# Attention: three banks for the first scores, one bank shared by projection, transposes, maxima and values

## What was changed

PSUM has eight banks, and the kernel uses all of them before and after. The bank that held the projection of query and key becomes a third bank of the ring of first scores. The projection is written into the bank `a_ma`, which also holds the transposed input and the transposed maxima (columns 0 to 255) and the values (columns 256 to 511). A score now waits for the maximum three scores back rather than two (with other distances at the first steps of an even window, as the ring is counted anew there). New waits keep the shared bank in order: the values wait for the low part of the next batch's projection, the projection waits for the copy of the maxima before it, and at the start the second transpose waits for the first low part.

```diff
-        ring = [own.enter_context(nc.psum_tensor(f"a_ring{i}", [P, 2, S], F32)) for i in range(2)]
+        ring = [own.enter_context(nc.psum_tensor(f"a_ring{i}", [P, 2, S], F32)) for i in range(3)]
...
-        qk = own.enter_context(nc.psum_tensor("a_qk", [P, 2, S], F32))
         ma = own.enter_context(nc.psum_tensor("a_ma", [P, 512], F32))
+        qk = ma[:, :].rearrange("p (k n) -> p k n", k=2)
...
+        APART = {(0, 0): 2, (0, 1): 2, (0, 2): 5}
+
+        def bank_of(k, par):
+
+            return ring[(k + par) % 3]
...
-                            nc.vector.tensor_reduce(mx[:, qt, g, 2 * ip:2 * ip + 2], ring[k % 2][:, :, :], AX.X, ALU.max).then_inc(s["max"], 1)
+                            nc.vector.tensor_reduce(mx[:, qt, g, 2 * ip:2 * ip + 2], bank_of(k, par)[:, :, :], AX.X, ALU.max).then_inc(s["max"], 1)
...
                 def transposed(b):
                     need(pe, s["n_h0"], TB * b)
                     if isinstance(b, int) and b == 1:
-                        pe.wait_ge(s["ht"], 1)
+                        pe.wait_ge(s["qk_lo"], 1)
...
-                def values(b, par):
-                    need(pe, s["mt"], 2 * b)
-                    if isinstance(b, int) and b == 0:
-                        pe.wait_ge(s["ht"], 2)
+                def values(b, par, nxt):
+                    if nxt:
+                        pe.wait_ge(s["qk_lo"], b + 2)
+                    else:
+                        pe.wait_ge(s["mt"], 2 * b)
...
                 def project(b):
                     pe.wait_ge(s["ht_lo"], b + 1)
-                    need(pe, s["qk_lo"], b)
+                    need(pe, s["mt"], 2 * (b - 1))
...
-                    if k > 1 or not isinstance(b, int) or b > 0:
-                        pe.wait_ge(s["max"], 16 * b + k - 1)
-                    nc.tensor.matmul(ring[k % 2][:, :, :].rearrange("p a n -> p (a n)"), qs[par][0:M_ROW, g, qt * P:(qt + 1) * P],
+                    need(pe, s["max"], 16 * b + k + 1 - APART.get((par, k), 3))
+                    nc.tensor.matmul(bank_of(k, par)[:, :, :].rearrange("p a n -> p (a n)"), qs[par][0:M_ROW, g, qt * P:(qt + 1) * P],
...
-                            values(b, par)
+                            values(b, par, nxt)
```

More of the change, by code:

```diff
@@ L489, in low @@
                     need(dve, s["stack_out"], STACK_OUT * b)
-                    nc.vector.tensor_tensor(qk_lo[:, :, :], qk[:, :, :], qk_hi[:, :, :].bitcast(F32), ALU.subtract).then_inc(s["qk_lo"], 1)
+                    nc.vector.tensor_tensor(qk_lo[:, :, :], qk, qk_hi[:, :, :].bitcast(F32), ALU.subtract).then_inc(s["qk_lo"], 1)
                 def values(b, par):
@@ L629, in high @@
                     need(act, s["stack_out"], STACK_OUT * b)
-                    nc.scalar.activation(qk_hi[:, :, :], qk[:, :, :], ACT.Copy).then_inc(s["qk_hi"], 1)
+                    nc.scalar.activation(qk_hi[:, :, :], qk, ACT.Copy).then_inc(s["qk_hi"], 1)
                 def maxima(b, half, par):
```

## What the kernel has to compute

```python
h = _layernorm(x, axis=-1) * (1 + ca) + sa
Q = jnp.einsum('bsd,hdk->hbsk', h, W_query)
K = jnp.einsum('bsd,hdk->hbsk', h, W_key)
V = jnp.einsum('bsd,hdv->hbsv', h, W_val)
scores = norm * jnp.einsum('hbqk,hbnk->hbqn', Q, K)
attn = _softmax(scores, axis=-1)
heads = jnp.einsum('hbqn,hbnv->hbqv', attn, V)
x = x + ga * jnp.einsum('hbqv,hve->bqe', heads, W_out)
```

## Where the time went without the edit

| | us |
|---|---|
| time before, median of 3 runs (lowest, highest) | 637.47 (632.41, 638.21) |
| the profiled execution's own time | 636.39 |
| its span in the profile | 634.6 |
| first scores of attention, first to last start | 39.8 to 181.2 |
| TensorE, matmuls busy in the span | 519.4 (82%) |
| VectorE busy | 400.2 (63%) |
| ScalarE busy | 298.4 (47%) |

### One profiled run, no edit

One profiled execution on the slowest core, in us unless ns is written; L12 is line 12 of the kernel. 1 busy time (PEld: TensorE's weight loads), 2 busy tenths in 40 slices (PEclk: granted clock), 3 DMA queues, 4 the chain that ended last, 5 costly groups with the idle time before them and its releaser, 6 DMA issues. The chain is left out here.

```text
span 634.6 us, 9376 instructions
## 1 busy us (share of the span) xinstructions
PE 519.4 (82%) x3098; PEld 409.7 (65%) x3098; DVE 400.2 (63%) x1065; ACT 298.4 (47%) x513; POOL 150.5 (24%) x171
## 2 busy tenths in 40 slices
PE   2348889899986579889999999768736899999985
PEld 2235667666654458678777788456625788888874
DVE  7437877788777466786976867346633565555541
ACT  1106666667675335547446554322302344555452
POOL 4411110100000026454554556502111111111000
PEclk9999998999999589999999999668956899999999
DMA  9363333233221000000000000000000000000002
GB/s 205 91 179 85 97 100 99 64 88 95 56 78 56 18 0 2 0 0 2 0 2 2 0 1 2 0 1 0 2 0 1 0 2 1 0 0 2 2 7 60
DMA packets 34077, 22.16 MB, mean 35 GB/s; under 512 B 12699, under 2 KB 32757, under 8 KB 34037
## 3 DMA queue, kind: packets, MB, share of 16 engines
q1 hardware_dynamic: 27266, 21.45, 12.4%
q10 hardware_dynamic: 6770, 0.21, 0.6%
HBM read 14.29 MB, written 7.36 MB: 34 GB/s over the span
## 5 line engine op out<-in xcount | busy, mean ns | idle before, releaser
L587 DVE TENSOR_REDUCE a_mx<-a_ring 128x2 f32<-128x512 f32 x128 | 86.2, 686 | 36.2 <-PE a_ring L739 36.1
L954 POOL TENSOR_TENSOR e_aw_lo<-e_aw,e_aw_hi 128x512 fp32r<-128x512 f32 x68 | 88.4, 1307 | 67.7 <-ACT e_aw_hi L1105 67.6
L642 ACT ACTIVATE a_pt<-a_st 128x512 f32<-128x512 f32 x128 | 74.8, 596 | 39.4 <-PE a_st L762 38.4
L739 PE MATMUL a_ring<-a_kblk,a_qs 96*128 96x512 f32 x128 | 64.5, 510 | 21.4 <-DMA a_qs<-stacks 18.5
L1032 DVE TENSOR_TENSOR e_su<-e_sg,e_u 128x512 f32<-128x512 f32 x68 | 46.5, 684 | 37.8 <-PE e_u L1163 23.0
L1100 ACT ACTIVATE e_sg<-e_g 128x512 f32<-128x512 f32 x68 | 40.4, 594 | 52.4 <-PE e_g L1163 52.2
L762 PE MATMUL a_st<-a_qs,a_kblk 128*128 128x256 f32 x256 | 55.8, 300 | 1.2 <-ACT a_qs L634 1.2
L1105 ACT ACTIVATE e_aw_hi<-e_aw 128x512 fp32r<-128x512 f32 x68 | 42.4, 627 | 26.0 <-DVE e_aw L1041 24.4
L762 PEld LDWEIGHTS a_st<-a_qs,a_kblk 128*128 128x128 f32 x256 | 47.7, 196 | 10.3 <-ACT a_qs L634 3.4
L739 PEld LDWEIGHTS a_ring<-a_kblk,a_qs 96*128 96x128 f32 x128 | 25.9, 204 | 40.2 <-DVE a_mx L587 16.9
L1041 DVE TENSOR_TENSOR e_aw<-e_su,e_w 128x512 f32<-128x512 f32 x64 | 43.9, 688 | 8.2 <-POOL e_aw_lo L954 1.5
(11 more groups left out here) (318 smaller groups left out, 1173.7 us busy)
## 6 DMA issues: line engine op xcount, KB each, us to landing
stacks<-a_qk_hi SPq DMA_DIRECT2D x32, 128.0 KB, 2.4
a_kblk<-stacks SPq DMA_DIRECT2D x32, 96.0 KB
a_qs<-stacks SPq DMA_DIRECT2D x8, 384.0 KB
stacks<-a_qk_lo SPq DMA_DIRECT2D x16, 128.0 KB, 2.4
out_dram<-x SPq DMA_DIRECT2D x1, 896.0 KB, 4.6
p_wmod<-in_L_wmod_dram SPq DMA_DIRECT2D x2, 384.0 KB
wln_b<-n_L_ffn_expert_gate_dram SPq DMA_DIRECT2D x1, 512.0 KB, 11.0
raw<-n_L_ffn_expert_gate_dram SPq DMA_DIRECT2D x1, 512.0 KB, 9.0
```

The costliest lines, as they stand in the source:

```text
L587: nc.vector.tensor_reduce(mx[:, qt, g, 2 * ip:2 * ip + 2], ring[k % 2][:, :, :], AX.X, ALU.max).then_inc(s["max"], 1)
L642: nc.scalar.activation(pt[:, g % 2, nt, 2 * ip:2 * ip + 2, :], st[k % 2][:, :, :], ACT.Exp, scale=ATTN_SCALE).then_inc(s["pt"], 1)
L739: nc.tensor.matmul(ring[k % 2][:, :, :].rearrange("p a n -> p (a n)"), qs[par][0:M_ROW, g, qt * P:(qt + 1) * P], kblk[par][0:M_ROW, g, 2 * ...
L954: nc.gpsimd.tensor_tensor(aw_lo[:, n % HL, :], aw[:, n % AW, :], aw_hi[:, n % HL, :].bitcast(F32), ALU.subtract).then_inc(s["aw_lo"], 1)
```

## Expected

A loop through DMA, not the ring of first scores, was taken as the bound. Six windows at 0.95 us gave 5.7 us; with about 1 us won in window 7, net about +4.7 us: 642.0 us, range 634.0 to 649.0.

## Timing with the edit

New time over old: 1.008, so slower.

| | before | after |
|---|---|---|
| median, us (runs) | 635.28 (16) | 640.33 (16) |
| lowest to highest, us | 631.69 to 639.01 | 638.03 to 643.54 |
| profiled execution, own time / span, us | 636.39 / 634.6 | 641.78 / 639.9 |
| first write of the high part to first read of the stacks, mean of windows 1 to 6, us | 6.28 | 7.28 |

The kernel became slower: the ratio of after to before is 1.008, with a 95% interval of 1.0055 to 1.0105, which is 3.5 to 6.7 us of 635.28.

The account below looks back on a forecast made before the run.

Parts of the forecast that it names:

- one new wait: At step 5, TensorE waits about 1.3 us for VectorE to read the projection's low part, moving score 6 and all behind.
- a window is steps 0 to 10 plus about 5.5 us for the reads: Whole window: time won in steps 11 to 15 only lengthens the DMA wait; time lost before step 10 moves everything.
- the third bank has little to give: Scores waiting for maxima: 9.8 us over 100 us, mostly short spells; one real wait in steps 5 to 10, 0.33 us.
- the projection's own new wait: At the projection: costs nothing, as the shifted scores before it already waited for the same copy of maxima.
- the net per window: End of step 10, windows 1 to 6: about 0.95 us later each, hence reads and next window too; 5.7 us in all.
- the last window: Window 7, which has no projection: may win about 1 us from the ring of first scores.
- The strongest way to the other side: Steps 6 to 10: stall made up, most of 9.8 us ring waits removed, about 630 us; over 1% faster had chance 0.12.

## Review

### Why the prediction was right

Forecast were 642.0 us in a range of 634 to 649, that is 0.7% more than the 637.47 us of the first three runs of the old kernel; measured were 640.33 us, 0.8% more than the 635.28 us of sixteen.

A window is the attention's work on one batch, 16 steps. In it the next batch's queries and keys are projected, split into a high and a low part, written to DRAM and read back for the next window; the reads are issued when the last shifted score of step 10 has ended.

The main cause of the slowdown is one new wait, and it was named: the projection of the next batch now fills the bank into which the values go, so TensorE, which works in order, stands at step 5 until VectorE has read the projection for its low part. The trace shows 6.9 us of this wait in six windows, 1.15 us each, none before. With this wait alone added to the old kernel (two banks, projection in its own bank) it took 642.18 us against 636.51 us; with the values moved behind step 6 in the changed kernel it took 636.06 us, the time of before.

That the kernel feels this wait hangs on where it lies. The prediction read that a window is steps 0 to 10 plus about 5.5 us for the reads, so that work behind step 10 only shortens a wait. Ten matmuls added to the old kernel, about 1.15 us a window, made the time from the write of the high part (step 4) to the reads 1.14 us longer and the kernel 1.0% slower (0.3 to 1.8%) when they stood in step 8 (median 644.75 us). In step 12 they cost nothing measurable in the total (637.00 us), where they took the place of the wait for the reads. The 5.5 us held for the window that was read, not for all: from issue to first score the reads took 5.40 to 6.80 us in the windows of the old kernel, 6.07 us in the mean of six.

That the third bank has little to give was right as well, and its reason too: of the 9.8 us that the profile before puts down to the maxima at weight loads in 100 us, 6.6 us are 16 spells of 0.41 us behind a block of products whose matmuls still run, and in the same 100 us after there are 14 of them. What went away are spells of about 0.33 us ahead of step 8's score. That the projection's own new wait costs nothing was right: TensorE's waits after hold none at the projection, and the shifted scores ahead of it wait 1.2 us in six windows for the copy of the maxima, as before.

The sizes of three terms were off, and partly against each other. The stall was put at 1.3 us and measured 1.15 us. The third bank was to give back 0.33 us a window, a wait that did vanish from step 8; but of this only 0.16 us reached the end of step 10 (from the write of the high part to the reads 7.44 us with the wait and two banks, 7.28 us with three). So the net per window was 1.0 us against 0.95 us forecast, 6.03 us in six windows against 5.7. And the last window, which has no projection, was to win 1 us from the ring of first scores: from the last read to the first load of the feed-forward weights, near its end, it took 19.43 us before and 19.22 us after. The 0.2 us are within what other runs differ by: 19.28 to 19.74 us in three with two banks, 19.44 us in one with three. The strongest way to the other side, that TensorE catches up within steps 6 to 10 for a time of about 630 us, did not come.

Some of the closeness is luck. In the two profiled executions 2.0 of the 6.03 us were made up by reads that happened to take less time after (34.4 against 36.4 us in six windows, from issue to first score), while 1.4 of the 5.3 us between the two spans lie outside the window loop. The forecast held neither.

One thing stays open. With the values moved to step 6 the time from write to read still sums to 1.9 us more than before over six windows, while the interval of the kernel's time (2.9 us less to 1.3 us more) says that at least about half a microsecond comes back elsewhere. In its profiled execution the reads of windows 1 to 6 took 35.3 us against 36.4 us before. Whether this holds for the other runs, and whether the third bank has a part in it, is not shown.

The Trainium skill says under "Perfetto Trace Analysis", Identifying the Most-Contended Engine, that the busy share of matmuls is no good measure of how close TensorE is to its limit. No run here tests that: the matmuls added late took up time that the profile had counted as waiting (7.6 us for the reads in six windows, 0.3 us with them). Under "PSUM — Partial Sum Buffer", PSUM bank collisions raise a hardware error, the Trainium skill advises to guard PSUM by bank (and quadrant) and not by address; no run here shows a collision, but it is a reason to count the waits that come with each tenant of a bank.

### What to carry to other kernels

Giving one tile a bank of its own by putting two others together trades one wait for another: ask which engine must now stand until the new bank-mate has been read, and what that reader does first. Then ask whether that point lies ahead of or behind the issue of the transfer that closes the loop; here ten matmuls of about 1.15 us a window cost 1.14 us a window ahead of that issue, and about 0.3 us behind it. A use of the shared bank that follows its reader by one step more can make the trade free, as when the values were computed one step later (636.06 against 636.51 us).

### What was not expected of the hardware

In the trace before, the granted clock stood at 0.50 (1.2 GHz) from about 95.2 to 98.5 us, and in that after from about 113.7 to 117.1 us; around these it was 1.00 (2.4 GHz). From the first score of a window to the write of the high part it took 7.24 us with this drop in it against 6.10 us in the same window of the other trace, and 6.83 against 5.78 us, about 1.1 us each time. Each drop came within 2 us of the end of the longest wait for the reads of that trace from 60 us on (1.96 us until 93.32, 1.65 us until 112.43). Yet a wait of 1.73 us before (until 112.99) was followed by none. With ten matmuls added in step 12 of the old kernel, where from 60 us on no wait for the reads was over 0.2 us, the clock stayed full from 60 to 200 us. What decides is not shown.

The reads were no constant either: in the old kernel 5.40 to 6.80 us passed from their issue to the next window's first score. So the spacing between two events inside a window, here from the write of the high part to the reads, is a finer ruler than the difference of whole windows.
